# A message-passing layer on one core: first gathers issued in the stage before, joined loads for the last tile, one expert's weights in flight

**Trace summary.** How to read it: one execution, slowest core, us unless ns; L and a number is a source line. 1 busy time by engine, 2 the same in 40 slices (tenths; PEclk the granted TensorE clock), 3 DMA queues, 4 the chain that set the end, 5 groups by cost and what they waited for, 6 DMA issues and landing times. The chain is left out here.

```text
span 1553.3 us, 28645 instructions
## 1 busy us (share of the span) xinstructions
PE 1422.2 (92%) x8206; PEld 877.4 (56%) x8207; DVE 1041.3 (67%) x2289; ACT 700.5 (45%) x1482; POOL 588.0 (38%) x641
## 2 busy tenths in 40 slices
PE   7999996999999999999969999999997288999986
PEld 3444433333333333333348887878886177999973
DVE  6988892566666666666648888888884533555538
ACT  4666662344444444444426555564653122232335
POOL 3311134777777777777600111111111112333320
PEclk8999996999999999999979999999998689999999
DMA  3434337888888888887767766767651297222226
GB/s 110 127 95 117 97 100 276 303 253 266 269 249 268 254 264 267 254 270 247 226 142 186 176 177 169 185 160 186 167 133 51 87 344 268 70 74 69 75 90 207
DMA packets 162510, 284.61 MB, mean 183 GB/s; under 512 B 30876, under 2 KB 110080, under 8 KB 162425
## 3 DMA queue, kind: packets, MB, share of 16 engines
q1 hardware_dynamic: 113783, 150.62, 34.4%
q0 software_dynamic: 39088, 123.83, 24.8%
q10 hardware_dynamic: 9554, 9.14, 2.1%
HBM read 240.74 MB, written 42.75 MB: 183 GB/s over the span
## 5 line engine op out<-in xcount | busy, mean ns | idle before, releaser
L941 POOL DMA_INDIRECT e_hid<-proj_kept,n_src x416 | 396.9, 954 | 144.8 <-issue 139.3
L956 PE MATMUL e_ps_h<-n_w1b,e_attr 128*128 128x512 f32 x832 | 393.4, 613 | 26.9 <-DVE e_hid L1038 14.2
L1038 DVE TENSOR_TENSOR e_hid<-e_ps_h,e_hid 128x1024 f32<-128x1024 f32 x207 | 252.3, 1224 | 155.1 <-PE e_ps_h L956 96.5
L1070 ACT ACTIVATE e_hid<-e_hid 128x1024 f32<-128x1024 f32 x207 | 218.7, 1056 | 299.4 <-DVE e_hid L1038 296.1
L956 PEld LDWEIGHTS e_ps_h<-n_w1b,e_attr 128*128 128x128 f32 x832 | 149.0, 191 | 273.4 <-issue 173.2
L1916 POOL DMA_INDIRECT rows_kept<-u_z,u_row x50 | 50.4, 1008 | 383.3 <-issue 314.2
L2050 ACT ACTIVATE m_hT<-m_ps_h,w_b 128x128 f32<-128x128 f32 x256 | 73.2, 368 | 189.3 <-PE m_ps_h L2009 150.3
L2110 POOL DMA_INDIRECT outs_kept<-m_y,m_to_row x64 | 77.6, 1212 | 200.0 <-DVE m_y L2067 191.8
L2009 PEld LDWEIGHTS m_ps_h<-m_zT,m_w_tile 128*128 128x128 f32 x1024 | 128.7, 198 | 7.7 <-DVE m_zT L2082 4.2
L2009 PE MATMUL m_ps_h<-m_zT,m_w_tile 128*128 128x128 f32 x1024 | 129.3, 281 | 3.4 <-DVE m_zT L2082 3.4
L1663 DVE TENSOR_TENSOR u_head_b<-u_head_a,u_head_b 128x2048 f32<-128x2048 f32 (+1 forms) x52 | 112.2, 2162 | 28.4 <-ACT u_head_b L1555 28.4
(11 more groups left out here) (278 smaller groups left out, 1921.2 us busy)
## 6 DMA issues: line engine op xcount, KB each, us to landing
e_attr<-in_attrT SPq DMA_DIRECT2D x34, 768.0 KB, 6.3
u_head_b<-qT_kept SPq DMA_DIRECT2D x96, 256.0 KB, 4.4
w_w<-in_ew SPq DMA_DIRECT2D x32, 512.0 KB, 5.6
u_head_a<-qT_kept SPq DMA_DIRECT2D x96, 128.0 KB, 3.3
m_z<-rows_kept ACTq DMA_DIRECT2D x64, 132.0 KB, 2.1
e_hid<-proj_kept,n_src POOLq DMA_INDIRECT x416, 3.8
proj_kept<-a_proj SPq DMA_DIRECT2D x24, 256.0 KB, 2.5
qT_kept<-a_qT SPq DMA_DIRECT2D x48, 128.0 KB, 2.5
```

The source lines that it names most:

```text
L941: nc.gpsimd.indirect_dma_start(out=hid[slot][0:r, lane, :], out_offset=None, in_=d["proj"][:, :], in_offset=bass.IndirectOffsetOnAxis(ap=c ...
L956: last = nc.tensor.matmul(ps_h[j][0:r, lane % 2, :], attr[p][:, at:at + r], w1b[:, :], start=True, stop=True)
L1038: last = nc.vector.tensor_tensor(hid[slot][:, 2 * j:2 * j + 2, :], ps_h[j][:, :, :], hid[slot][:, 2 * j:2 * j + 2, :], ALU.add)
L1070: last = nc.scalar.activation(hid[slot][:, 2 * j:2 * j + 2, :], hid[slot][:, 2 * j:2 * j + 2, :], ACT.Relu)
```

**Old kernel.**

| | us |
|---|---|
| median of 3 runs | 1554.68 (1550.08 to 1555.94) |
| the profiled execution | 1555.08 |
| its span, first to last instruction | 1553.3 |
| PE busy | 1422.2 (92%) |
| DVE busy | 1041.3 (67%) |
| ACT busy | 700.5 (45%) |
| POOL busy | 588.0 (38%) |

**Reference program.**

```python
xn = layernorm(x)
e = relu(concat(xn[src], edge_attr) @ W1 + b1) @ W2 + b2
agg = segment_sum(e, dst) / max(count(dst), 1)
h = relu(concat(xn, agg, u) @ W3 + b3) @ W4 + b4
x = x + (layernorm(h + xn) * gamma + beta) + attention(xn)
z = layernorm(x)
top2, weights = top_k(z @ gate_w + gate_b, 2)
moe = sum over the two chosen experts of weights * (relu(z @ w1[e] + b1[e]) @ w2[e] + b2[e])
out = x + layernorm(z + moe) * gamma2 + beta2
```

**Modification.** Four things. The first step's four gathers (`hid_0`) and the first quad's attributes (`attr_0`) get buffers and semaphores that outlive the node stage and are issued at the end of its programs, by POOL and SP; the blank store moves from behind the last tile to tile NT-3 = 22's step. The node stage's semaphores are cleared by ACT at the start of the edge stage, not by SP in a block between, and the number of passes is read behind the first pass. In the update stage the loads of units 24 and 25 are joined over the heads: 4 in `load_a`, 8 in `load_b`, instead of 16 each. In the expert stage SP loads expert e + 1 when expert e has landed: one in flight instead of two.

```diff
@@ node_phase @@
-    def clear_sems(self):
-        with self.nc.Block(no_gpsimd_drain=True) as block:
-            @block.sync
-            def _(sp):
-                for sem in self.sems:
-                    sp.sem_clear(sem)
...
                 pool.wait_ge(acc_cleared, FB + 1)
                 pool.wait_ge(blank_made, 2)
+                pool.wait_ge(src_in, 48)
+                for p in range(2):
+                    pool.wait_ge(p_stored[p], 16 * ((NT + 1 - p) // 2 + 1 - p))
+                for lane in range(LANES):
+                    nc.gpsimd.indirect_dma_start(
+                        out=c["hid_0"][:, lane, :], out_offset=None, in_=d["proj"][:, :],
+                        in_offset=bass.IndirectOffsetOnAxis(ap=c["src"][:, lane * G:lane * G + 1].bitcast(U32), axis=0)).then_inc(c["rows_in_0"][lane // 2], 16)
...
+                def store_blank():
+                    sp.wait_ge(blank_made, 2)
+                    sp.dma_start(bass.AP(tensor=d["rows"].tensor, ...), blank[:, :, :]).then_inc(blank_stored, 16)
...
                     if known(t, 1):
                         store_qT(t, i if p else i - 1, 1 - p, P)
+                    if isinstance(t, int) and t == NT - 3:
+                        store_blank()
...
                 each_tile(sp, body)
-                sp.wait_ge(blank_made, 2)
-                sp.dma_start(bass.AP(tensor=d["rows"].tensor, ...), blank[:, :, :]).then_inc(blank_stored, 16)
+                sp.dma_start(c["attr_0"][:, :], a["attrT"][:, 0:LANES * G * P]).then_inc(c["attr_in_0"], 16)
                 store_qT(NT, NT // 2, 0, LAST)
...
-        l.clear_sems()
+        c["to_clear"] = list(l.sems)
@@ edge_phase, edge_pass @@
-        passes = nc.values_load(c["passes"][0:1, 0:1], min_val=1, max_val=(N + W - 1) // W + 1)
         edge_pass(True, w, *everything)
+        passes = nc.values_load(c["passes"][0:1, 0:1], min_val=1, max_val=(N + W - 1) // W + 1)
...
-                sp.dma_start(attr[p][:, 0:width], a["attrT"][:, bass.ds(q * (LANES * G * P), width)]).then_inc(attr_in[p], 16)
+                if not (first and isinstance(q, int) and q == 0):
+                    sp.dma_start(attr[p][:, 0:width], a["attrT"][:, bass.ds(q * (LANES * G * P), width)]).then_inc(attr_in[p], 16)
...
                     if q >= 2:
                         pool.wait_ge(seg_done, (q - 2) * G + u + 1)
+                    if first and q == 0 and u == 0:
+                        continue
...
         @block.scalar
         def _(act):
+            if first:
+                for sem in c["to_clear"]:
+                    act.sem_clear(sem)
@@ update_phase @@
                 def load_a(g):
-                    for h, n in lanes_of(g):
-                        for line in range(LINES):
-                            to = head_a[p][line * HD:(line + 1) * HD, :, :].rearrange("f h n -> f (h n)")[:, h * WIDE:h * WIDE + n]
-                            sp.dma_start(to, bass.AP(tensor=qT_d.tensor, offset=features(line, j, h, g), ap=[[row, HD], [1, n]])).then_inc(a_in[p], 16)
+                    for line in range(LINES):
+                        sp.dma_start(head_a[p][line * HD:(line + 1) * HD, :, 0:w],
+                                     bass.AP(tensor=qT_d.tensor, offset=features(line, j, 0, g), ap=[[row, HD], [WIDE, PER], [1, w]])).then_inc(a_in[p], 16)
...
                     for k in range(2):
-                        for h, n in lanes_of(g):
-                            for half in range(2):
...
+                        for half in range(2):
+                            to, at = head_b[p][half * HD:(half + 1) * HD, 2 * k:2 * k + 2, :, :], features(LINES - 1 + 2 * k * LINES, j, 0, g)
+                            if g < NU:
+                                sp.dma_start(to.rearrange("f b h n -> f b (h n)"), ...
+                            else:
+                                for b in range(2):
+                                    sp.dma_start(to[:, b, :, 0:w],
+                                                 bass.AP(tensor=qT_d.tensor, offset=at + b * LINES * row, ap=[[row, HD], [WIDE, PER], [1, w]])).then_inc(b_in[p][k], 16)
@@ expert_phase @@
                 load_expert(sp, a, w, 0)
                 sp.dma_start(b1[:, :, :], a["eb1"].rearrange("f (e k) -> f e k", e=NE)).then_inc(w_in[0], 16)
-                load_expert(sp, a, w, 1)
                 for e in range(NE):
                     sp.wait_ge(w_in[e % AHEAD], 48 * (e // AHEAD + 1) + (16 if e % AHEAD == 0 else 0))
                     sp.sem_inc(weights_ready, 1)
-                    if e + 2 < NE:
-                        load_expert(sp, a, w, e + 2)
+                    if e + 1 < NE:
+                        load_expert(sp, a, w, e + 1)
```

More of the change, by code:

```diff
@@ L142, in __exit__, with high @@
         return self.ctx.__exit__(*a)
+    def high(self, name, shape, dt=F32):
+        return self.ctx.enter_context(self.nc.sbuf_tensor(self.tag + name, shape, dt, side="right"))
     def sb(self, name, shape, dt=F32):
@@ L365, in load_bounds @@
                     sp.dma_start(span[:, :], d["bounds"][1:2, :]).then_inc(bounds_in, 16)
+                def store_blank():
+                    sp.wait_ge(blank_made, 2)
+                    sp.dma_start(bass.AP(tensor=d["rows"].tensor, offset=d["rows"].offset, ap=[[WR, P], [CAP * WR, NE], [1, WR]]), blank[:, :, :]).then_inc(blank_stored, 16)
                 def store_qT(n, i, p, r):
@@ L397, in _ @@
                 each_tile(sp, body)
-                sp.wait_ge(blank_made, 2)
-                sp.dma_start(bass.AP(tensor=d["rows"].tensor, offset=d["rows"].offset, ap=[[WR, P], [CAP * WR, NE], [1, WR]]), blank[:, :, :]).then_inc(blank_stored, 16)
+                sp.dma_start(c["attr_0"][:, :], a["attrT"][:, 0:LANES * G * P]).then_inc(c["attr_in_0"], 16)
                 store_qT(NT, NT // 2, 0, LAST)
@@ L845, in edge_phase @@
     with Memory(nc, "e_") as l:
-        attr = [l.sb(f"attr{p}", [P, LANES * G * P]) for p in range(2)]
-        hid = [l.sb(f"hid{s}", [P, LANES, HID]) for s in range(2 * G)]
+        attr = [c["attr_0"], l.sb("attr1", [P, LANES * G * P])]
+        hid = [c["hid_0"]] + [l.sb(f"hid{s}", [P, LANES, HID]) for s in range(1, 2 * G)]
         hot = [l.sb(f"hot{p}", [P, LANES, G, W]) for p in range(2)]
@@ L855, in edge_phase @@
                                       "window_ready", "sum_done", "lane_done", "acc_done")}
-        attr_in = [l.sem(f"attr_in{p}") for p in range(2)]
-        rows_in = [[l.sem(f"rows_in{s}{j}") for j in range(2)] for s in range(2 * G)]
+        attr_in = [c["attr_in_0"], l.sem("attr_in1")]
+        rows_in = [c["rows_in_0"]] + [[l.sem(f"rows_in{s}{j}") for j in range(2)] for s in range(1, 2 * G)]
         everything = (nc, c, a, d, attr, hid, hot, hot_sum, window, ps_h, ps_w, ps_s, sems, attr_in, rows_in)
+        edge_pass(True, w, *everything)
         passes = nc.values_load(c["passes"][0:1, 0:1], min_val=1, max_val=(N + W - 1) // W + 1)
-        edge_pass(True, w, *everything)
         with nc.If(passes > 1):
@@ L1274, in features @@
                     return qT_d.offset + at + (2 * j + k) * WIDE
-                def lanes_of(g):
-                    return [(0, PER * WIDE)] if g < NU else [(h, LAST) for h in range(PER)]
                 def load_a(g):
-                    p, row, j = g % 2, BLOCKS * H * WIDE, g % 2 * 2
-                    for h, n in lanes_of(g):
-                        for line in range(LINES):
-                            to = head_a[p][line * HD:(line + 1) * HD, :, :].rearrange("f h n -> f (h n)")[:, h * WIDE:h * WIDE + n]
-                            sp.dma_start(to, bass.AP(tensor=qT_d.tensor, offset=features(line, j, h, g), ap=[[row, HD], [1, n]])).then_inc(a_in[p], 16)
+                    p, w, row, j = g % 2, width_of(g), BLOCKS * H * WIDE, g % 2 * 2
@@ L2280, in gps_layer_kernel @@
             }
-            node_phase(nc, m, c, a, d)
-            with Memory(nc, "v_") as v:
+            with Memory(nc, "f_") as f:
+                c |= {
+                    "hid_0": f.high("hid_0", [P, LANES, HID]),
+                    "attr_0": f.high("attr_0", [P, LANES * G * P]),
+                    "attr_in_0": f.sem("attr_in_0"),
+                    "rows_in_0": [f.sem(f"rows_in_0{j}") for j in range(2)],
+                }
+                node_phase(nc, m, c, a, d)
+                v = Memory(nc, "v_")
                 w = UpdateWeights(v)
                 edge_phase(nc, m, c, a, d, w)
+            with v:
                 update_phase(nc, m, c, a, d, w)
```

13 lines of the change are left out of this document (6 added, 7 removed).

**Effect.** Run time went down by 1.6%.

The changed kernel takes 1528.38 us (median of 4 runs, 1525.57 to 1532.58) beside 1554.41 for the kernel before; the ratio is 0.9838, 95% interval 0.9812 to 0.9863. The prediction was 1527 with a range of 1518 to 1540. The profiled execution has a span of 1527.0 us where that of before had 1553.3, so 26.3 us have to be found between the two traces.

The account below looks back on a forecast made before the run. POOL's gather queue was taken to bound the edge stage, late last loads the update stage's end, weight traffic the expert stage's early tiles. 1555.08 - 10.7 - 10.3 - 6.5 = 1527.6, against the median 1527; range 1518 to 1540.

Parts of the forecast that it names:

- Edge part: Border of node and edge stage: POOL's remaining 412 gathers start 11.4 us earlier, less 0.7 for the read; 10.7 gained.
- the price of the read behind the stage: Border behind the edge stage: reading the number of passes there costs 0.7 us.
- Update part: End of the update stage: fewer DMAs let the last heads arrive sooner; 10.3 us gained, bounds 5.8 to 10.6.
- the clock's term: End of the update stage: PE keeps full clock through the last second layer; 2.5 us of the gain.
- Expert part: Expert stage: one expert in flight loses 11.1 us instead of 18.4, less 0.8 on tile 1; 6.5 gained.
- The contention term: Expert stage: weight traffic delays tile rows less with one expert in flight, 11.1 us lost instead of 18.4.
- the size of the stalls with one in flight: Expert stage: about 0.4 us per tile over 18 tiles, then two tiles stalled 1.9 each by the residual load.
- The other term: Expert stage, tile 1: the second expert, issued after the first, is ready later; 0.8 us lost, bounds 0 to 4.4.
- The first rival: Expert stage: rows land in 5.6 us whenever any weight moves; the stage loses 4.7, total 1538; chance 0.20.
- The second rival: Update stage: issue time goes by rows, not DMAs, so joined loads gain nothing; total 1537; chance 0.08.
- The third: Expert stage: weight cycle 9.5 us, tiles stall 1.9 all along; 34 lost, total 1567; chance 0.04.

Follow-up runs that it names:

- the twin: The changed kernel with two experts' weights in flight again instead of one; 1534.43 us beside 1527.74 on the same chip, 1529.32 in an earlier run.
- The 8-buffer kernels: The changed kernel with 8 buffers for a tile's rows instead of 4, loaded 7 tiles ahead: 1513.57 us with one expert in flight, 1512.43 with two.
- the clears alone: The changed kernel with first gathers, first attributes and blank store back in their old places, ACT's clears and the later read kept; 1536.05 us.

**Why the prediction held, point by point.**

**Edge part, 10.7 forecast.** The start of the fifth gather was to move 11.4 us; behind the copy's end it moved 11.2 in the profile after, and it moved back by 10.7 in the run that undid it; that run's time says 12. The order of arrivals came as told: POOL's moved gathers done ahead of ACT, SP no longer last, clears behind the cover of DVE's first sum. The gathers began at 234.23 and not at 232: POOL's wait for the stores ended at 233.3, 3.5 behind the last issue where 2.1 was forecast, and 0.9 passed before the first gather. This cost nothing, as 2 us were left. The step that missed is the price of the read behind the stage: 0.7 forecast, nothing measured.

**Update part, 10.3 forecast.** From tile 23's second layer to the end of the last one the profile saves 10.62, and by the same terms: projection comes 1174.11 - 1163.03 = 11.08 behind tile 23's second layer, not 16.97 (5.9, forecast 5.8); from there to the last products 3.98, not 6.80 (2.8, forecast 3.0 with half the clock's term in it); the products themselves 3.66, not 5.56. What I did not have is what follows: the clock's term of 2.5 assumed that full speed stays, and in this execution it fell behind the last second layer and took 1.5 back. In the nine other executions with the joined loads, one of them the changed kernel's own, the stretch from there to the first weight load took 27.90 to 27.99, as before, so this is the execution's, not the change's. The gain itself is steady: from tile 23's second layer to the end of the last one it is 18.71 to 18.73 in all ten executions with the joined loads and 26.84 to 29.33 in the four without, 8 to 10.6 us more.

**Expert part, 6.5 forecast.** The whole is 5.8 alone (3 to 8), 6.7 in one pair with the twin and nothing in the other, each pair with some 5 us either way. That is near the forecast; its terms are not. The contention term, 7.3, is too large. The 8-buffer kernels show what a stage without late rows takes, 232.9 from first to last scatter; above that the four kernels with two in flight and four buffers lose 16.8 to 19.2 (in the middle 18.4, the forecast's number), and the eight with one 12.5 to 18.1, in the middle 14.2, where the forecast was 11.1. So the gain is 4.2. The step that failed is the size of the stalls with one in flight, 0.4 a tile over 18 tiles and two of 1.9: in the profile after, the lowest of the eight, the first 11 tiles pay 0.46 each, later ones 2.2 together, and the residual load stalls two tiles by 1.9 and 3.2; the others pay more, in no one place, and one of them (the clears alone) with 18.1 as much as with two in flight. The other term, 0.8 lost on tile 1, isn't there in the changed kernel: DVE waits 3.30 for the weights instead of 2.29, but from tile 0's first product to tile 1's it takes 4.72, as before, in both of its executions. In the seven others with one in flight it is 4.8 to 5.8. What makes up the rest is the start of the stage: to the first scatter 18.6 to 21.4 us with one in flight (middle 19.5) against 18.3 to 21.7 (middle 21.2), and with that goes whether the first tiles run at full clock. That the number in flight decides this isn't shown. So the total came out near in part by luck: the contention term was 3.1 too large, and the start of the stage, where the forecast had only the loss of 0.8, gave 1.7.

**The first rival**, rows that land in 5.6 whenever any weight moves, is out by the rows: 3.3 in the median, 2.0 in the gaps, 4.4 at most between 1228 and 1285. The Trainium skill (DMA: Bandwidth & Descriptors, section "Queues, rings and completion order") says that the engines take turns between queue rows. By that alone the count in flight would not matter, and the stage would have lost 4.7 us. The trace agrees with it only behind a load that lasts: around the 3 MB residual load (1303 to 1331) rows took 5.0 in the median and up to 6.2. With one expert in flight the queue runs empty between loads (DMA engines busy 0.75 instead of 1.00, rows at 2.0 in the gaps), and that is where the gain is. **The second rival** is out by the run that undid the loads. **The third**: the weights' cycle was 6.3 us (15 of them from 1211.21 to 1305.48), near the 5.9 and far from 9.5.

**What to carry over.**

What stands on a stage's border is worth its full length when the engine that sets the next stage's pace has nothing else to catch up with; look for the last to arrive, for housekeeping after the meeting, and for work of the next stage whose data are already there. Where a load is late now and then, more lead for it is worth more than a shorter queue: with four more tiles of lead the number of experts in flight no longer mattered, and the gain on top, some 15 us, was more than twice the 5.8 of the shorter queue. A term that is a product of a small stall and many tiles needs the whole stretch in which the cause is active, as a thinner stream lasts longer.

**What the runs showed that I had not expected.**

- Reading a register behind the edge stage instead of ahead of it takes away an idle stretch of DVE that no wait explains, within 8 us of the update stage's start: 3.59, 4.88, 1.82 and 2.13 us in the four kernels with the read ahead, 0 to 1.1 in the ten with it behind. With it goes the 1.66 of my table: from DVE's last sum to the first second layer the four take 19.6 to 22.2 (middle 21.3), the ten 17.5 to 20.5 (middle 19.3). The forecast had charged 0.7 for the read on this border. But the time of the kernel with this alone did not move by more than its measurement tells (0.9 us less, from 3.7 less to 2.0 more), and what DVE does there isn't shown.
- Full DMA queues (355 GB/s) cost PE nothing, as long as no load is late: busy 47.00 of 47 us.
- The 16 first-layer products of the expert stage's tile 1 ran at half clock (3.78 us; granted 0.50 from 1219.5 to 1226 in the profile after) in six of the 14 executions, the changed kernel's two among them, at full clock in seven (2.05 in the first run with two in flight) and in part in one, with the same number of experts in flight. The first scatter comes 20.8 to 21.7 us into the stage where they are not at full clock and 18.3 to 19.9 where they are, some 2 us.
- The node stage ended up to 5 us apart in kernels that have it word for word, and the difference is there by the third tile's `proj` copy (at 34.5 to 39.4 us).
